# A layer norm's gain and shift moved from VectorE to GpSimd in the last conv layer of a graph network

**Profiler page.** One profiled execution on the slowest core, in us unless ns is written; L12 is line 12 of the kernel. 1 busy time (PEld: TensorE's weight loads), 2 busy tenths in 40 slices (PEclk: granted clock), 3 DMA queues, 4 the chain that ended last, 5 costly groups with the idle time before them and its releaser, 6 DMA issues. The chain is left out here.

```text
span 8159.9 us, 130258 instructions
## 1 busy us (share of the span) xinstructions
PE 4922.3 (60%) x25679; PEld 3537.0 (43%) x25679; DVE 6191.6 (76%) x29086; ACT 4759.2 (58%) x13636; POOL 5286.4 (65%) x5272
## 2 busy tenths in 40 slices
PE   4103333258888578888477777739960186666661
PEld 1002222236666456666355555525530165555551
DVE  9807777748888568888488888866768678877776
ACT  0007888737777457777366666654534366655653
POOL 7767777457777277776375555507753477777774
PEclk8555555579999789999698998869985598888885
DMA  3335556424444244444244433325646433333331
GB/s 101 100 102 112 130 127 131 110 78 155 157 157 153 90 125 160 154 154 155 71 133 133 133 129 129 128 84 187 205 167 221 140 109 109 100 101 103 105 100 37
DMA packets 480676, 1036.10 MB, mean 127 GB/s; under 512 B 226925, under 2 KB 232236, under 8 KB 479878
## 3 DMA queue, kind: packets, MB, share of 16 engines
q1 hardware_dynamic: 316102, 720.08, 27.3%
q0 software_dynamic: 163904, 309.78, 14.3%
HBM read 557.39 MB, written 472.92 MB: 126 GB/s over the span
## 5 line engine op out<-in xcount | busy, mean ns | idle before, releaser
L1522 POOL DMA_INDIRECT xs<-tab,rec x1176 | 1160.8, 987 | 759.0 <-DVE cA L1664 290.5
L1524 POOL DMA_INDIRECT xd<-tab,rec x1176 | 1154.1, 981 | 358.4 <-issue 354.8
L1607 ACT ACTIVATE z<-p_a 128x512 f32<-128x512 f32 x1176 | 697.2, 593 | 544.2 <-PE p_a L1462 536.1
L1601 ACT ACTIVATE st<-xs,cb 128x128 f32<-128x128 f32 x2352 | 805.1, 392 | 210.6 <-DVEq L1713 210.6
L1462 PE MATMUL p_a<-ident,st 128*128 128x128 f32 x2352 | 507.9, 299 | 487.9 <-DVE st L1675 483.2
L1675 DVE SCALAR_TENSOR_TENSOR st<-st,cg 128x128 f32<-128x128 f32 x2352 | 723.8, 348 | 78.7 <-DVE norm L691 48.2
L1553 PE MATMUL p_a<-w_own,xt 128*128 128x256 f32 x2352 | 753.2, 404 | 17.9 <-ACT xt L1592 17.6
L1556 PE MATMUL p_y<-w_qk,xt 128*128 128x258 f32 x2352 | 757.3, 406 | 0.7 <-ACT xt L1592 0.5
L1664 DVE CUSTOM_DVE_ANT_0 junk<-p_y,xs 128x129 f32<-128x129 f32 x2352 | 584.9, 286 | 112.6 <-PE p_y L1556 110.9
L1462 PEld LDWEIGHTS p_a<-ident,st 128*128 128x128 f32 x2352 | 284.4, 147 | 832.2 <-DVE st L1675 776.4
L1466 PE MATMUL p_m<-w_val,z 128*128 128x128 f32 x2352 | 596.2, 337 | 0.0
(11 more groups left out here) (698 smaller groups left out, 16721.7 us busy)
## 6 DMA issues: line engine op xcount, KB each, us to landing
states<-st SPq DMA_DIRECT2D x168, 910.0 KB
own<-tab SPq DMA_DIRECT2D x168, 448.0 KB
tab<-o SPq DMA_DIRECT2D x168, 448.0 KB
in<-tab SPq DMA_DIRECT2D x168, 448.0 KB
runs<-run SPq DMA_DIRECT2D x112, 448.0 KB, 3.0
res<-out SPq DMA_DIRECT2D x112, 448.0 KB
tab<-out SPq DMA_DIRECT2D x112, 448.0 KB
angles<-st SPq DMA_DIRECT2D x56, 532.0 KB, 3.1
```

The source lines that it names most:

```text
L1522: pool.indirect_dma_start(xs[:, i, j, 0:D], None, table, bass.IndirectOffsetOnAxis(ap=rec[:, i, SRC, j : j + 1], axis=0)).then_inc(got_in[ ...
L1524: pool.indirect_dma_start(xd[:, i, j, :], None, table, bass.IndirectOffsetOnAxis(ap=rec[:, i, PLACE, j : j + 1], axis=0)).then_inc(got_in[ ...
L1601: ins = act.activation(state_of(r, j)[:, h, :], xs[:, c.slot(UB), j, 0:D], ACT.Copy, scale=co.b[:, c.slot(2), h, j : j + 1])
L1607: act.activation(z[:, c.slot(RING), j, :], p_a[two(c, j)][:], ACT.Copy).then_inc(st_copied, 1)
```

**Timings so far.**

| what | value |
|---|---|
| median time | 8159.56 us |
| time of the profiled execution | 8161.65 us |
| span of the profile | 8159.9 us |
| VectorE (DVE) busy | 6191.6 us, 76% |
| GpSimd (POOL) busy | 5286.4 us, 65% |
| TensorE (PE) busy | 4922.3 us, 60% |
| ScalarE (ACT) busy | 4759.2 us, 58% |
| ln_gamma pass of the last conv layer, 56 times | from 4115.0 to 5440.9 us of the span |

**Reference program.**

```python
for l in range(LAYERS):                       # 3
    h = _transformer_conv(x, src, tgt, edge_attr, Wq[l], bq[l], Wk[l], bk[l], Wv[l], bv[l], We[l], Wskip[l], bskip[l])
    h = jax.nn.elu(h)
    x = _layer_norm(x + h, ln_g[l], ln_b[l])  # last l: y = normed * ln_g + ln_b
return x
...
x = _layernorm(x + _L1_gnn_ref(...), axis=-1) # norm of (residual + y)
```

**Modification.** In the last conv layer alone, GpSimd does two passes over a tile of 128 x 896 for the chunk that lies eight behind the one it gathers: behind the gathers of column 5 it adds ln_beta to `res`, and behind those of column 6 it multiplies `y2` by ln_gamma. Each signals `shifted`. VectorE drops its two passes and does one add of the two tiles, now in column 4 and not in column 2. ScalarE applies the first norm in columns 3 to 5 (3, 2 and 2 rows) and not in 3 to 6 (2, 2, 2 and 1).

```diff
@@ gpsimd
+                def fetch(c, j):
+                    i = c.slot(UB)
+                    if j == 0:
+                        wait(pool, rec_in[i], (c.use(UB) + 1) * 16, passed)
+
+                    wait(pool, scored, c.count(J, j + 1 - 3 * J), passed)
+                    pool.indirect_dma_start(xs[:, i, j, 0:D], None, table,
+                                            bass.IndirectOffsetOnAxis(ap=rec[:, i, SRC, j : j + 1], axis=0)).then_inc(got_in[i], 16)
+                    pool.indirect_dma_start(xd[:, i, j, :], None, table,
+                                            bass.IndirectOffsetOnAxis(ap=rec[:, i, PLACE, j : j + 1], axis=0)).then_inc(got_in[i], 16)
+
                 def one(t, u):
-                    c, i = Chunk(k, t, u), u % UB
...
+                    c, normed = Chunk(k, t, u), Chunk(k, t, u, -NORMED)
                     for j in range(J):
...
+                        if c.there:
+                            fetch(c, j)
+                        if last and normed.there:
+                            r = res[:, normed.slot(2)]
+                            v = y2[:, normed.slot(RING)]
+                            if j == 5:
+                                pool.wait_ge(res_in[normed.slot(2)], (normed.use(2) + 1) * 16)
+                                pool.tensor_tensor(r, r, every(k.ln_b), ALU.add).then_inc(shifted, 1)
+                            if j == 6:
+                                pool.wait_ge(norm.applied, normed.count(1, 1))
+                                pool.tensor_tensor(v, v, every(k.ln_g), ALU.mult).then_inc(shifted, 1)
+
+                walk(k, pool, one, 0, NORMED if last else 0)
@@ scalar
-                            apply(c3, norm, part(c3, 2), target, range(2 * (j - 3), min(2 * (j - 2), J)),
+                            apply(c3, norm, part(c3, 2), target, ((0, 1, 2), (3, 4), (5, 6), ())[j - 3] if last else range(2 * (j - 3), min(2 * (j - 2), J)),
@@ vector
                             v4 = y2[:, c4.slot(RING)]
-                            if j == 0:
+                            if j == 4:
                                 affine.at(c4)
-                                dve.wait_ge(norm.applied, c4.count(1, 1))
-                                affine(dve.tensor_tensor(v4, v4, every(k.ln_g), ALU.mult))
-                            if j == 1:
-                                affine(dve.tensor_tensor(v4, v4, every(k.ln_b), ALU.add))
-                            if j == 2:
-                                dve.wait_ge(res_in[c4.slot(2)], (c4.use(2) + 1) * 16)
+
+                                dve.wait_ge(shifted, c4.count(2, 2))
                                 affine(dve.tensor_tensor(v4, v4, res[:, c4.slot(2)], ALU.add))
                                 dve.nop().then_inc(res_free, 1)
```

More of the change, by code:

```diff
@@ L1448, in conv @@
         affine_done, small_done, res_free, passed = sem("affine_done"), sem("small_done"), sem("res_free"), sem("passed")
-        beside_done = sem("beside_done")
+        beside_done, shifted = sem("beside_done"), sem("shifted")
         finished = (norm2 if last else norm).applied
@@ L1453, in conv @@
         STORE = 7 if last else 4
+        NORMED = 8
         halves = lambda t: t.rearrange("p (h x) -> p h x", h=H)
@@ L1515, in _ @@
             def _(pool):
+                def fetch(c, j):
[7 more added lines that the diff above has]
+                                            bass.IndirectOffsetOnAxis(ap=rec[:, i, PLACE, j : j + 1], axis=0)).then_inc(got_in[i], 16)
                 def one(t, u):
-                    c, i = Chunk(k, t, u), u % UB
-                    wait(pool, rec_in[i], (c.use(UB) + 1) * 16, passed)
+                    c, normed = Chunk(k, t, u), Chunk(k, t, u, -NORMED)
                     for j in range(J):
[L1521 to L1527, removed]
+                        if c.there:
[10 more added lines that the diff above has]
+                walk(k, pool, one, 0, NORMED if last else 0)
             @b.tensor
```

**After the run.** The kernel now needs 1.6% more time.

The changed kernel takes 8293.45 us (8 runs, 8274.5 to 8307.61) against 8161.1 us for the kernel before (8 runs beside it). The ratio is 1.016, with a 95% interval of 1.0146 to 1.0174: 132 us slower. The profiled execution took 8304.81 us, with a span of 8303.1 us.

The account below looks back on a forecast made before the run. VectorE was taken to bound the last conv layer: 22.2 us per chunk after the change, about 23.7 with waits and collisions, a gain of 1.3 us over 53 full-length chunks, about 70 us. Prediction 8090 us, between 8030 and 8165.

Parts of the forecast that it names:

- VectorE bounds the layer.: Last conv layer: VectorE sets the pace, busy 175.7 of each 200 us, 22.0 us per 25.0 us chunk; GpSimd not the limit.
- What leaves VectorE is worth 2.2 to 2.8 us per chunk, 121 to 155 us.: Last conv layer: ln_gamma and ln_beta passes, 1.08 + 1.09 us, plus up to 0.25 and 0.34 us waits, over 56 chunks.
- A GpSimd pass takes about 2.0 us, and GpSimd has just room for two.: Last conv layer: two passes at 2.0 us beside 17.9 us of gathers, about 22 us per chunk, equal to VectorE's 22.2.
- Some waits in its queue and some collisions: Last conv layer, GpSimd's queue and collisions: chunk of about 23.7 us, a gain of 1.3 us, about 70 us over 53 chunks.
- The way to slower: two passes block VectorE whole, 4.0 us back, about 8225 us.: Last conv layer: both 2.0 us passes block two-input VectorE work, 4.0 us back against 2.8 saved, 1.2 us x 56; slower 0.2.
- the two-input instructions: VectorE's passes with two SBUF inputs, said to stand still while GpSimd's passes run, up to 4.0 us per chunk.
- The state updates: VectorE, one in every column: named among the two-input passes that stand still while GpSimd's passes run; no separate size.
- the first half of that rule: SBUF: a two-SBUF-input VectorE instruction and a GpSimd instruction that reads SBUF exclude each other; no row showed it yet.

**Why the prediction was wrong.**

**The main cause.** GpSimd's two passes hold VectorE up, and VectorE sets the pace of the last conv layer. With the passes left out and everything else of the change kept, the kernel took 8028.9 us; with them 8293.5 us. Of these 264 us, 17.5 us come once, at the start of the layer, where a pass stands behind GpSimd's gathers; the rest is 4.6 us per chunk, for 4.2 us of GpSimd work, against the 2.4 us per chunk that VectorE was spared. In the trace it shows as grown busy time of instructions that nobody changed: the copy of seven means per partition went from 0.171 to 1.456 us in the mean of its two per chunk, and a pass on the tile z (128 x 896, two inputs in SBUF) from 1.09 to 2.84 us. Moving the same two passes in time, onto VectorE's statistics (bn_stats and bn_aggr, which kept their 1.45 and 0.58 us), brought the kernel to 8123.8 us, 170 us faster with the same work on every engine, and faster than before the change (ratio 0.9955).

- **VectorE bounds the layer.** Right in the steady part: GpSimd, ScalarE and TensorE kept waiting for it after the change, and the chunk grew by about what VectorE lost (4.6 us for 4.9 us of longer instructions; with both passes moved to a moment that still met small instructions, 3.2 us for 3.1). At the start of the layer it failed once: VectorE waited 23.3 us for GpSimd's first product, while GpSimd issued the gathers that run ahead.
- **What leaves VectorE is worth 2.2 to 2.8 us per chunk, 121 to 155 us.** Right: without the passes the kernel took 129 us less than the kernel before it was measured beside, 2.3 us in each of 56 chunks.
- **A GpSimd pass takes about 2.0 us, and GpSimd has just room for two.** Right: 2.08 to 2.10 us, and its gathers still waited for VectorE's scores (148.6 us in 800). There was luck in the sum. It took 0.91 us, GpSimd's time for 7 elements, as its smallest, and added VectorE's time for 896; but two groups of GpSimd `tensor_tensor` on one element took 0.56 us in the trace of the kernel before. The Trainium skill (GPSIMD Engine Reference, Performance versus the Vector engine) gives 4497 ns for an add of 2048 elements, which led to an estimate of 1.97 us; the trace agrees within about 0.13 us.
- **"Some waits in its queue and some collisions", a chunk of about 23.7 us.** This is the step that failed. It put 1.5 us for collisions and waits together on top of the 22.2 us that VectorE would need, with no row behind it; the collisions took 4.6 us per chunk. The growth was taken as a matter of chance overlap, when it is a matter of place: both passes stand behind gathers that VectorE's own score releases, so that they land at nearly the same point of each chunk, on instructions that stand still under them: the first on the copy of the means in 29 of 29 chunks, the second on the pass on z in 20.
- **The way to slower: two passes block VectorE whole, 4.0 us back, about 8225 us.** This way was given a chance of 0.2, and it is the one that came about, but larger. The hold is longer than the pass, 4.6 and not 4.0 us per chunk: a copy that takes 0.17 us took 2.70 us over a pass of 2.08 us. The saving was taken at its upper end, 2.8 us, and measured 2.4 us. The wait at the start of the layer had no term. And what would stand still was named as the two-input instructions, whereas over half of the loss, 2.6 of 4.9 us, was on a one-input copy. The state updates, which the forecast named too, were not the ones that met a pass, and kept their 0.35 us.

The Trainium skill (SBUF — State Buffer, Who interferes with whom) says that a VectorE instruction with two SBUF inputs contends with a GpSimd instruction that reads SBUF, that copies and `tensor_scalar`, when their operands meet the conditions of a two-port mode, can contend with a GpSimd instruction of either kind, and that the one that comes second blocks fully. The runs agree: a `tensor_tensor` of 14 elements took 1.89 us beside a pass that reads, in place of 0.17; the pass on z took 3.63 us beside such a pass and its plain 1.07 us across one that only writes; the copy and the `tensor_scalar` took 1.45 and 1.37 us beside the pass that only writes; and a score with one input in PSUM (TensorE's result memory) and the statistics kept their times. The prediction cited the first half of that rule and left out the second.

TensorE's granted clock fell in the middle of the layer, from 0.92 before to 0.82 after (means over 200 us, between its levels of 1.2 and 2.4 GHz). It is not the main cause: with the passes on the statistics it was 0.84, and the kernel was faster than before.

That the ports of SBUF are what the two engines contend for is the account of the Trainium skill (SBUF — State Buffer, Who interferes with whom); the runs show that they exclude each other, and for which instructions, not through what.

**What to carry to other kernels.**

Work moved from a limiting VectorE to an idle GpSimd is not free even when GpSimd has the time. By this case, price it as the full length of the GpSimd pass on VectorE, and some tenths of a microsecond more, unless it lies beside instructions that don't stand still (here the statistics, and scores that read PSUM). Look at the start of the pipeline by itself: an engine that runs ahead answers late the first time (here 23.3 us). To find such a loss, compare the mean durations of unchanged instructions between the two traces, small ones first; lists of waits don't show it. A signal that times the other engine must stand behind a wait for a result, or it runs ahead of the instructions in front of it.

**What the runs showed that was not expected.**

- A copy of 128x7 elements takes 0.171 us alone and up to 2.70 us beside a GpSimd pass. The smallest instructions lose most by proportion.
- In the changed kernel the hold began some 0.4 to 0.5 us ahead of GpSimd's row, the pass standing directly behind a gather. That is no rule: with the passes first moved beside the statistics, two state updates with both inputs in SBUF took their plain 0.60 us together and ended 0.10 us ahead of such a row. Why was not resolved.
- Whether a GpSimd instruction reads decides what it holds up. The pass on z, with two inputs in SBUF, took 3.63 us where GpSimd read and wrote, and 1.07 us where it only wrote, though both started 0.6 us ahead of GpSimd's row.
- A GpSimd pass that only writes 896 elements takes 0.86 us, and holds up VectorE's copy and `tensor_scalar` (1.45 and 1.37 us, running at the same time, in place of 0.17 and 0.16).
- A signal that VectorE gave without a wait of its own reached GpSimd so early that the pass began 2.4 us ahead of the instruction that the signal was written in front of.
